# A second buffer for weight pair 1 of the routed experts, in the upper half of the h buffer

## The diff under test

Pair 1 gets a second buffer, `spare1`, in the upper 16 KB of each partition of `hbuf`. The h rows of the routed blocks now stand 256 columns apart instead of 1,024, so that they take only the lower 8 KB; the shared expert still uses all of `hbuf`. The gather of pair 1 for the next group is issued at the head of the gathers of the third block of a group, which in program order come after all gathers of the small block; it was at the head of the gathers of the next group's first block. All else in the order of the gathers stays.

```diff
--- before.py
+++ after.py
@@ -39,7 +39,9 @@
 ORDER = [b for j in range(NSMALL) for b in (("b", 2 * j), ("s", j), ("b", 2 * j + 1))]
 ORDER += [("b", PER * NSMALL + a) for a in range(PER)]
 GRP = [min(_b // 3, NSMALL) for _b in range(NBLK)]
-P0_SLOT = [0] + [_g % 2 for _g in GRP] + [0]
+SLOT = [0] + [_g % 2 for _g in GRP] + [0]
+NSP = 2
+HST = 256
 XCOL = []
 for _kind, _j in ORDER:
     XCOL.append(_j * (BIG // 128) if _kind == "b" else NBIG * (BIG // 128) + _j * (SMALL // 128))
@@ -144,6 +146,7 @@
 
     h0 = pos[0]
     hbuf = sb("hbuf", 16 * 1024, BF16)
+    spare1 = sb("spare1", 8192, BF16, off=h0 + 16384)
     w8 = sb("w8", 4096, BF16, off=h0)
     v2 = sb("v2", 2048, BF16, off=h0 + 8192)
     khat = sb("khat", 1024, BF16, off=h0 + 12288)
@@ -228,7 +231,7 @@
         s_wq = [sem(f"wq{q}") for q in range(2)]
         s_wo = [sem(f"wo{q}") for q in range(2)]
         s_slab = [sem(f"pair{s}") for s in range(NPAIR)]
-        s_spare = sem("pair0_spare")
+        s_spare = [sem(f"pair{s}_spare") for s in range(NSP)]
         s_xr = [sem(f"xr{q}") for q in range(3)]
         s_x1st = [sem(f"x1st{q}") for q in range(3)]
         s_sa = sem("sa_load")
@@ -263,14 +266,16 @@
                              "y_a", "y_v", "sa_a", "sa_v", "fin_sa", "fin_y", "fin_stats", "fin_rstd", "fin_out"))
         block = stack.enter_context(nc.Block())
 
+        spares = [spare, spare1]
+
         def pair_buf(seq, s):
-            return spare if s == 0 and P0_SLOT[seq] else ring[s]
+            return spares[s] if s < NSP and SLOT[seq] else ring[s]
 
         def pair_sem(seq, s):
-            return s_spare if s == 0 and P0_SLOT[seq] else s_slab[s]
+            return s_spare[s] if s < NSP and SLOT[seq] else s_slab[s]
 
         def pair_ready(eng, seq, s):
-            n = len([x for x in range(seq + 1) if s > 0 or P0_SLOT[x] == P0_SLOT[seq]])
+            n = len([x for x in range(seq + 1) if s >= NSP or SLOT[x] == SLOT[seq]])
             eng.wait_ge(pair_sem(seq, s), 16 * n)
 
         def store_shared(sy, c):
@@ -285,9 +290,11 @@
             sy.dma_start(out=OUT[f * 128:(f + 1) * 128, :], in_=xfs(u)).then_inc(s_out[u % 3], 16)
 
         def pair_free(gp, seq, s):
-            prev = max([x for x in range(seq) if s > 0 or P0_SLOT[x] == P0_SLOT[seq]], default=-1)
+            prev = max([x for x in range(seq) if s >= NSP or SLOT[x] == SLOT[seq]], default=-1)
             if prev == -1:
                 n, d = G_A, D_A
+                if s == 1:
+                    gp.wait_ge(s_dmm, D_A)
             elif prev == 0:
                 n, d = 8 * (s + 1), D_A
             else:
@@ -429,10 +436,12 @@
             for b in range(1, NBLK):
                 if b + 1 < NBLK:
                     gather_x(b + 1)
-                nxt = b + 2 if b % 3 == 1 else None
-                if nxt is not None and nxt < NBLK:
-                    gather_pair(nxt, 0)
-                for s in range(0 if b % 3 else 1, NPAIR):
+                if b % 3 == 1 and b + 2 < NBLK:
+                    gather_pair(b + 2, 0)
+                if b % 3 == 2 and b + 1 < NBLK:
+                    for s in range(1, NSP):
+                        gather_pair(b + 1, s)
+                for s in range(0 if b % 3 else NSP, NPAIR):
                     gather_pair(b, s)
             for s in range(4):
                 pair_free(gp, NBLK + 1, s)
@@ -710,13 +719,13 @@
                                            rhs(k, half), start=(k == 0), stop=(k == 7))
                         mm.then_inc(s_umm if up else s_gmm, 1)
 
-            def down_part(s, c, hcol, ready):
+            def down_part(s, c, hst, ready):
                 for ki in range(8 * (s - 4), 8 * (s - 3)):
                     if ready:
                         te.wait_ge(s_h, ready(ki))
                     for oh in range(2):
                         w0 = (ki % 8) * 1024 + oh * 512
-                        mm = te.matmul(bank(4 + 2 * (c % 2) + oh), hbuf[:, ki * 1024 + hcol:ki * 1024 + hcol + 128],
+                        mm = te.matmul(bank(4 + 2 * (c % 2) + oh), hbuf[:, ki * hst + c * 128:ki * hst + c * 128 + 128],
                                        ring[s][:, w0:w0 + 512], start=(ki == 0), stop=(ki == 15))
                         if ki == 15:
                             mm.then_inc(s_dmm, 1)
@@ -735,7 +744,7 @@
                     for s in (4, 5):
                         if c == 0:
                             pair_ready(te, seq, s)
-                        down_part(s, c, c * 128, (lambda ki: g0 + 2 * ki + 1) if c == 0 else None)
+                        down_part(s, c, 1024, (lambda ki: g0 + 2 * ki + 1) if c == 0 else None)
 
             def xg_transpose(b):
                 for c in range(nsub(b)):
@@ -795,7 +804,7 @@
                 for s in (4, 5):
                     pair_ready(te, b + 1, s)
                     for c in range(nsub(b)):
-                        down_part(s, c, c * 128, (lambda ki: G_OF[b] + ki + 1) if c == 0 else None)
+                        down_part(s, c, HST, (lambda ki: G_OF[b] + ki + 1) if c == 0 else None)
             for it in range(16):
                 gate_up(NBLK + 1, it, G_OF[NBLK] + 2 * it, 512, shrhs(1), 2)
             te.wait_ge(s_ya, NYT)
@@ -1457,7 +1466,7 @@
             for b in range(NBLK):
                 n = 128 * nsub(b)
                 for it in range(16):
-                    up_mul(G_OF[b] + it, n, hbuf[:, it * 1024:it * 1024 + n])
+                    up_mul(G_OF[b] + it, n, hbuf[:, it * HST:it * HST + n])
                     if it == 8 and b + 1 < NBLK:
                         xgt_evac(b + 1)
                 for c in range(nsub(b)):
```

## The computation

```python
def _expert(x, Wg, Wu, Wd):
    return jax.nn.silu(x @ Wg.T) * (x @ Wu.T) @ Wd.T
shared = _expert(x, Wg_s, Wu_s, Wd_s)            # H = 1024, I = 2048
probs = jax.nn.sigmoid(jnp.einsum('bsh,eh->bse', x, Wr) + rb)
scores, idx = jax.lax.top_k(probs, TOP_K)        # TOP_K = 2 of 8
cw = (jax.nn.one_hot(idx, E_ROUTED, dtype=x.dtype) * scores[..., None]).sum(-2)
out = shared
for e in range(E_ROUTED):
    out = out + cw[..., e:e + 1] * _expert(x, Wg[e], Wu[e], Wd[e])
```

## Baseline

| | |
|---|---|
| median of the runs | 1843.96 us |
| profiled execution | span 1844.9 us on the slowest core (1819.1 to 1844.9 us) |
| TensorE (PE) busy | 1653.6 us, 90% |
| chain that ended last, weights into ring | 10% of the span |
| chain that ended last, weights into spare | 8% of the span |
| granted TensorE clock, slowest core | 0.964 |
| one group in the trace | big 889.93 to 932.59, next group's big 932.59 to about 985.3, small 990.44 to 1014.11 |

### Profiler output for the unedited kernel

How to read it: one execution, slowest core, us unless ns; L and a number is a source line. 1 busy time by engine, 2 the same in 40 slices (tenths; PEclk the granted TensorE clock), 3 DMA queues, 4 the chain that set the end, 5 groups by cost and what they waited for, 6 DMA issues and landing times.

```text
span 1844.9 us, 34724 instructions; the slowest of 8 cores (1819.1 to 1844.9 us)
## 1 busy us (share of the span) xinstructions
PE 1653.6 (90%) x12894; PEld 1060.8 (57%) x13024; DVE 666.3 (36%) x1322; ACT 420.3 (23%) x907; POOL 249.8 (14%) x273
## 2 busy tenths in 40 slices
PE   5998998989799999997997988979979889998796
PEld 2444554545444447875865767758657667663343
DVE  2445776767725312221211212112111112113676
ACT  2233444444421101211211111112111111111100
POOL 2000000000000101221111112211211121103232
PEclk9999999989989999998999999999989999999898
DMA  9945111111293649297495692993956938799875
GB/s 157 182 75 93 58 59 58 59 58 58 65 184 64 112 119 172 53 177 156 74 174 114 120 189 70 155 188 61 176 126 107 182 88 138 155 181 233 260 238 196
DMA packets 61250, 239.14 MB, mean 130 GB/s; under 512 B 17504, under 2 KB 21728, under 8 KB 54944
## 3 DMA queue, kind: packets, MB, share of 16 engines
q0 software_dynamic: 41360, 169.67, 51.9%
q1 hardware_dynamic: 19728, 67.23, 10.1%
HBM read 711.31 MB, written 45.61 MB: 410 GB/s over the span
## 4 chain that ended last, share of the span: by engine, by line
PE 63%; DMA 23%; DVE 6%; issue 5%; ACT 1%; POOL 1%; DVEq 0%; another core or an unknown queue 0%; ACTq 0%; POOLq 0%; SPq 0%
PE PS L708 33%; PE PS L719 13%; DMA ring<-WALL,idxw 10%; PE PS L477 9%; DMA spare<-WALL,idxw 8%; PE PS L596 3%; DMA xp<-XPW 2%; DMA yb<-YS,idxy 2%; PE PS L578 1%; DMA OUT<-xf 1%; PE PS L571 1%; PE PS L745 1%; DVE bst L1123 1%; DVE sst L1182 0%; DVE stm L1179 0%
## 5 line engine op out<-in xcount | busy, mean ns | idle before, releaser
L708 PE MATMUL PS<-xgt,ring 128*128 128x256 bf16 (+1 forms) x5184 | 497.6, 258 | 26.1 <-DMA ring<-WALL,idxw 17.1
L708 PEld LDWEIGHTS PS<-xgt,ring 128*128 128x128 bf16 x5184 | 446.3, 99 | 73.0 <-issue 30.3
L719 PE MATMUL PS<-ring,hbuf 128*128 128x512 bf16 x1711 | 390.3, 387 | 46.2 <-DMA ring<-WALL,idxw 43.0
L1234 DVE TENSOR_TENSOR hbuf<-sg,PS 128x256 bf16<-128x256 bf16 (+2 forms) x432 | 183.6, 426 | 560.4 <-PE PS L708 511.0
L719 PEld LDWEIGHTS PS<-ring,hbuf 128*128 128x128 bf16 x1760 | 173.6, 99 | 256.8 <-issue 62.9
L935 ACT ACTIVATE sg<-PS 128x256 bf16<-128x256 f32 (+2 forms) x432 | 166.4, 388 | 631.6 <-PE PS L708 552.0
L406 POOL DMA_INDIRECT ring<-WALL,idxw x127 | 126.4, 995 | 835.2 <-PE PS L708 418.2
L708 PE MATMUL PS<-xb,ring 128*128 128x512 bf16 x1003 | 222.7, 381 | 17.6 <-DVE hbuf L1234 15.3
L708 PEld LDWEIGHTS PS<-xb,ring 128*128 128x128 bf16 x1024 | 100.5, 98 | 138.5 <-issue 19.9
L1471 DVE COPY xf<-PS 128x512 f32<-128x512 f32 x39 | 27.0, 692 | 305.5 <-PE PS L719 305.5
L981 ACT ACTIVATE xf<-PS 128x512 f32<-128x512 f32 x39 | 23.3, 597 | 320.4 <-PE PS L719 320.4
(11 more groups left out here) (212 smaller groups left out, 1179.8 us busy)
## 6 DMA issues: line engine op xcount, KB each, us to landing
ring<-WSH POOLq DMA_DIRECT2D x12, 2048.0 KB
YS<-xf SPq DMA_DIRECT2D x39, 512.0 KB
xf<-XR SPq DMA_DIRECT2D x16, 512.0 KB, 4.4
X1F<-xf SPq DMA_DIRECT2D x16, 512.0 KB, 2.8
xf<-X1F SPq DMA_DIRECT2D x16, 512.0 KB, 5.7
OUT<-xf SPq DMA_DIRECT2D x16, 512.0 KB, 6.4
xp<-XPW POOLq DMA_DIRECT2D x4, 1024.0 KB, 44.6
xb<-XW POOLq DMA_DIRECT2D x4, 1024.0 KB, 90.0
```

Source lines behind the costliest of these rows:

```text
L708: mm = te.matmul(bank(2 * up + c % 2, 0, n), pair_buf(seq, q)[:, up * 4096 + k * 512 + ii * 128:up * 4096 + k * 512 + (ii + 1) * 128], rhs ...
L719: mm = te.matmul(bank(4 + 2 * (c % 2) + oh), hbuf[:, ki * 1024 + hcol:ki * 1024 + hcol + 128], ring[s][:, w0:w0 + 512], start=(ki == 0), s ...
L1234: ve.tensor_tensor(hout, sg[:, (m % 2) * 512:(m % 2) * 512 + n], bank(2 + m % 2, 0, n), ALU.mult).then_inc(s_h, 1)
```

## A guess before measuring

The prediction took the weight queue to set the pace where the change acts, with 81.3 us of TensorE waits. Six changes of group give 39 us and the last perhaps 3: 1844 - 42 = 1802 us, range 1782 to 1820 us.

## On the chip

The edit saved 0.79% of the run time.

| | before | after |
|---|---|---|
| median of the runs | 1849.68 us (20 runs) | 1832.25 us (20 runs) |
| ratio to before, 95% interval | | 0.9921 (0.9900 to 0.9942) |
| profiled execution, slowest core | 1844.9 us | 1830.1 us |
| mean of the eight cores' spans | 1832.8 us | 1814.9 us |
| TensorE busy | 1653.6 us | 1653.9 us |

The kernel is 0.8% faster, about 15 us, where 42 us were predicted. Some of the runs here and in the experiments are of a disturbed chip, with a lower granted clock on some cores; the medians hold them, the ratios leave them out.

A forecast was written before the change was run, and what follows sets the result against it.

The forecast's parts named there:

- The mechanism: At changes of group, the small block waits for the weight queue to drain; pair 1 moves from full stretch to small block.
- the size of a pair: In the full stretch, six pairs take 85.4 us, 14.2 us each with stores and token rows; five take 71 us.
- the 8.0 us of later start: The full stretch begins with pair 2, issued at 912.83, instead of pair 1 at 904.85.
- the prediction's 6.5: The full stretch ends at 983.8 instead of 990.3, a gain of 6.5 us a group.
- The moved load was taken as free: In the small block, right after the drain, pair 1's 14 us fit into 23.9 us.
- Seven changes of group: Six changes of group of one form give 39 us; the last, waiting only in its down part, gives perhaps 3 us.
- the forecast waits: A wait of about 6 us ahead of the small block stays; most of the wait for pair 4 goes.
- The way to the slower side: Pair 1 takes over 24 us, the third block waits some 8 us in seven groups: about 1858 us; slower chance 0.03.

## Review

### Why the prediction was wrong

- **The mechanism was right.** It said that a small block, which fetches no weights, still waits until the weight queue has drained, and that pair 1 should go from the full stretch of this queue into the idle time of the small block. With pair 5's fetch left out of the stretch and its start kept, the kernel took 1791.49 us (ratio 0.9649), and the wait ahead of the small block fell from 6.4 to 0.1 us. The moved load does land in the small block: the DMA share there rose from 0.09 to 0.5 and more.
- **The main cause of the small gain: what the change takes out of the stretch, it nearly gives back by starting the stretch later, and the gain is the difference of two large terms.** A period from small block to small block shrank by only 3.0 us, from 123.9 to 120.9 us. The stretch from the first fetch to the next small block became 11.5 us shorter (84.7 to 73.2 us), and the time ahead of it 8.5 us longer (39.2 to 47.7 us), since pair 2's buffer comes free 8 us after pair 1's. With the second buffer kept and pair 1's load put back into the stretch, the period was 133.1 us and the time 1918.67 us, ratio 1.0326: 7.9 of the 9.2 us more are the later start, with nothing saved.
- **The step that failed is the size of a pair.** The prediction knew of the 8.0 us of later start, but divided 85.4 us by six and gave each pair 14.2 us "with the stores and token rows among them"; then it took one such share away. A pair is worth 12 to 13 us. With the moved load fetching nothing, five pairs took 72.6 us, so the sixth is worth 84.7 - 72.6 = 12.1 us; put back at the tail of the queue it cost 86.0 - 73.2 = 12.8 us. By 12.1 us, 12.1 - 8.0 = 4.1 us a period were there to gain, and not 14.2 - 8.0 = 6.2 (the prediction's 6.5 comes of rounding). An error of 15% in the pair took a third of the gain.
- **The trace of before had the price.** The queues in the full stretch of before (core 6, 904.85 to 990.20) and then of after (core 4, 916.70 to 991.20), as packets, MB and the share of the 16 engines' time that their packets took; q0 is the queue of the gathers, q1 that of the stores:

```profile
q0 software_dynamic: 1742, 13.11, 90.9%
q1 hardware_dynamic: 551, 2.02, 6.1%
```

```profile
q0 software_dynamic: 1708, 11.04, 88.3%
q1 hardware_dynamic: 572, 2.09, 7.1%
```

In before the gathers' packets took 0.909 x 85.35 = 77.6 us for 13.11 MB, 5.92 us/MB, and so 12.4 us for a pair of 2.10 MB. The removal of a pair leaves in place 5.2 us of stores, 2.8 us in which no packet moved (from the first fetch to 907.6), and within the 77.6 us an estimated 3.1 us, by the same price, for 0.52 MB of token rows. In the mean over periods 2 to 6 of all cores the three parts add up to the stretch within 0.5 us, with six pairs and with five:

| kernel | gathers' packets | stores' packets | first fetch to first packet | stretch |
|---|---|---|---|---|
| before | 77.5 | 5.3 | 2.0 | 84.7 |
| after | 66.1 | 5.3 | 2.2 | 73.2 |
| after, moved load fetches nothing | 65.5 | 5.3 | 2.3 | 72.6 |
| after, pair 1 back in the stretch | 78.5 | 5.4 | 2.2 | 86.0 |
| before, every output stored twice | 77.3 | 6.7 | 2.0 | 85.9 |

- **The moved load was taken as free and costs 1.1 us a period.** With its fetch left out the period was 119.8 us instead of 120.9: 0.5 us of it in the small block's gate and up part (17.5 against 18.0 us), 0.6 us in the stretch. So 4.1 - 1.1 = 3.0 us, as measured. The three come from the same table of periods, so that they meet is no test of its own.
- **Seven changes of group were counted, and the first gave nothing.** The first period is 125.0 us before and after. The stretch became 11.6 us shorter there too, but the time ahead of it 11.5 us longer (39.6 to 51.1 us), of which 2.7 us lie in the first small block's gate and up part (17.8 to 20.5 us). With the moved load fetching nothing this period was 121.9 us. Of the mean core's 17.9 us, five periods gave 15.0 and the last group 155.0 - 152.7 = 2.3, where the prediction had 39 and 3.
- **Of the forecast waits, one came otherwise.** The prediction let most of the wait for pair 4 go and about 6 us ahead of the small block stay. The waits for pairs 4 and 5 together fell from 5.4 to 1.4 us a period, but the one ahead of the small block rose from 6.4 to 8.2 us.
- **The way to the slower side did not come.** It was that the moved pair would need over 24 us and hold up the third block. The third block's time did not change (gate and up 28.9 us in both).
- Why the gathers' packets took 5.9 us/MB with all cores loading stays open.

The Trainium skill's page "DMA: Bandwidth & Descriptors", section "Anatomy of one DMA — SWDGE (gpsimd) path", gives a transfer as a fixed part of about 2.0 us and one by its bytes, at 436 GB/s. The trace agrees that a part does not go by the bytes, but shows it once a stretch and not once a load: 2.0 us from the first fetch to the first packet, in the mean of before. The page's rate makes an estimate of 4.8 us for the 2.10 MB written and 9.6 us for the 4.19 MB of f32 read; measured are 12.1 to 12.8 us for one more pair in the queue, and that decides.

### What to carry to other kernels

When a load is taken out of a full queue, price it by its queue's own time in that stretch (busy share of the queue times the stretch, over its MB), not by the stretch over the number of loads: 12.4 against 14.2 us here. Then ask whether the queue can still start as early: taking the first load saves its price less the delay until the next buffer is free. Taking the last leaves the start alone, and saves up to the wait behind the queue's end. Here, moving the last load of the queue (pair 0) by three lines, with no new buffer, cut the period by 6.0 us, against 3.0 us for the second buffer of pair 1. The time of the slowest core was nearly the same all the same, 1831.47 against 1832.25 us (ratios 0.9889 and 0.9921), for the reason told last below.

### What the runs showed that I had not expected

**A MB of stores cost less than half as much of a full stretch as a MB of gathers.** In the full stretch of before the stores' packets took 5.2 us for 2.02 MB, 2.6 us/MB, and the gathers' 5.9 us/MB. With every block output stored twice, the rate over the last 65 us ahead of a small block rose from 187 GB/s in the mean of the cores to 195, at a DMA share of 1.0 in both. So a share of 1.0 did not fix the bytes that moved; their kind did.

**A wait costs more than its length.** In after (core 4), behind 6.17 us of waiting, the granted clock was 0.51 for 3.8 us, the lower level of 1.2 GHz, and 144 matmuls took 9.82 us; in the kernel without pair 5's fetch, with no wait ahead, the same 144 took 3.74 + 4.63 us. Over periods 2 to 6 the small block's gate and up part took 17.4 us in before and 15.2 us on cores 4 to 7 of the kernel without pair 5's fetch. By the Trainium skill's page "TensorE: Matmul & The Clock Gate", section "Part 1: The HAM clock gate", the gate has two states, 1.2 and 2.4 GHz, by how busy the engine has been; the trace agrees, with 0.51 right behind the wait and 1.00 in the 21 us that follow.

**Four cores ran behind the other four as soon as the small block no longer waited.** The two kernels with pair 0 moved, and that without pair 5's fetch, had cores 0 to 3 slower by 33 to 45 us, median against median. The kernel with both pairs moved (die 0 is cores 0 to 3, die 1 cores 4 to 7):

```profile
die 0 (median of its cores): 1784.0 us, clock 0.972
die 1 (median of its cores): 1743.4 us, clock 0.980
```

In that kernel the small block's gate and up part took 22.6 us on cores 0 to 3 and 15.8 us on cores 4 to 7; over six periods this is the difference. It is not always the same four: in the first small block, which has next to no wait ahead of it, cores 4 to 7 of before took over 20 us and cores 0 to 3 took 15.3. TensorE at the start of a small block, core 2 and then core 5:

```profile
974.36 3.29 PE L717 MATMUL PS<-xgt,ring 128*128 128x128 bf16 x56
977.98 0.61 PE L717 MATMUL PS<-xgt,ring 128*128 128x128 bf16 x8 [0.33 <-DVE hbuf L1243]
980.15 0.61 PE L717 MATMUL PS<-xgt,ring 128*128 128x128 bf16 x8 [1.56 <-ACT sg L944]
```

```profile
1064.30 5.91 PE L717 MATMUL PS<-xgt,spare 128*128 128x128 bf16 x103
```

On core 2 each engine waits for the next for a microsecond or more, though their own instructions last the same 0.28 and 0.29 us (ACT and DVE) on both cores, and GpSimd is issuing gathers at that moment on both. Why the signals come late on four cores isn't shown. It is why the slowest core gained less than the mean period says. Waits of the same form on ScalarE are the 10.3 us that came up in the kernel after (core 4), 4.5 us of them at one place in the first small block.
